# Dense embedding: three column products from VectorE to GpSimd, an upper triangle for the products of h, and longer loop bodies

**Profiler page.** One profiled execution on the slowest core, in us unless ns is written; L12 is line 12 of the kernel. 1 busy time (PEld: TensorE's weight loads), 2 busy tenths in 40 slices (PEclk: granted clock), 3 DMA queues, 4 the chain that ended last, 5 costly groups with the idle time before them and its releaser, 6 DMA issues. The chain is left out here.

```text
span 4548.8 us, 78009 instructions
## 1 busy us (share of the span) xinstructions
PE 3707.0 (81%) x17865; PEld 2882.7 (63%) x17865; DVE 3273.1 (72%) x12026; ACT 2531.9 (56%) x7221; POOL 2720.8 (60%) x3451
## 2 busy tenths in 40 slices
PE   7888288887887867777774888888799997999997
PEld 2366177776776755555553666666677774776665
DVE  7999298998998945555553777777588894665655
ACT  0155177777777832222222654555599994655554
POOL 0077487776776757777776776777200006777775
PEclk9999699998999976666666998999899997999998
DMA  1033388777777744444443333343166654333442
GB/s 32 16 98 97 56 266 261 249 250 236 248 251 238 254 116 127 129 128 126 128 119 102 112 113 103 109 114 114 65 216 225 220 206 122 101 110 111 116 115 79
DMA packets 504853, 668.77 MB, mean 147 GB/s; under 512 B 120294, under 2 KB 378912, under 8 KB 504552
## 3 DMA queue, kind: packets, MB, share of 16 engines
q1 hardware_dynamic: 410472, 436.66, 31.0%
q0 software_dynamic: 94080, 229.20, 17.4%
HBM read 330.69 MB, written 356.05 MB: 151 GB/s over the span
## 5 line engine op out<-in xcount | busy, mean ns | idle before, releaser
L1975 POOL DMA_INDIRECT g_src_rows<-x_rows,g_gather_idx x196 | 190.9, 974 | 562.3 <-DMA g_gather_idx<-lists 499.1
L1343 POOL DMA_INDIRECT dst_rows<-embed,gather_idx x392 | 389.9, 995 | 155.6 <-issue 118.6
L1343 POOL DMA_INDIRECT src_rows<-embed,gather_idx x392 | 379.1, 967 | 119.4 <-issue 116.1
L1546 ACT COPY carry<-ps_a 32x136 f32<-32x136 f32 x392 | 103.6, 264 | 600.3 <-PE ps_a L1645 592.5
L1057 PE MATMUL ps_hth<-r,rw 128*128 128x256 f32 x1564 | 364.7, 388 | 1.0 <-ACT rw L990 0.9
L1857 PE MATMUL n_ps_z<-n_wsum,n_hT 128*128 128x256 f32 x1564 | 353.6, 379 | 0.0
L1094 PE MATMUL ps_x<-w2c,e1T 128*128 128x256 f32 (+1 forms) x782 | 224.2, 437 | 154.9 <-DVE x L938 154.3
L1057 PEld LDWEIGHTS ps_hth<-r,rw 128*128 128x128 f32 x1564 | 308.2, 197 | 47.6 <-ACT rw L990 1.8
L1643 PE MATMUL ps_a<-vals,same_src 128*128 128x136 f32 x784 | 221.2, 371 | 127.2 <-ACT carry L1546 124.9
L1857 PEld LDWEIGHTS n_ps_z<-n_wsum,n_hT 128*128 128x128 f32 x1564 | 289.4, 190 | 35.5
L826 POOL TENSOR_SCALAR n<-e,nmean,rstd 128x128 f32<-128x128 f32 x391 | 169.6, 448 | 228.4 <-DVE rstd L895 228.2
(11 more groups left out here) (249 smaller groups left out, 10762.2 us busy)
## 6 DMA issues: line engine op xcount, KB each, us to landing
embed<-xt SPq DMA_DIRECT2D x194, 528.0 KB
embed<-e SPq DMA_DIRECT2D x194, 264.0 KB
x_rows<-x SPq DMA_DIRECT2D x97, 528.0 KB, 5.4
n_x_in<-x_rows SPq DMA_DIRECT2D x97, 528.0 KB
xt<-in_x_dram SPq DMA_DIRECT2D x97, 512.0 KB
out_dram<-n_o_sb SPq DMA_DIRECT2D x97, 512.0 KB
keys<-sorted_key_rows SPq DMA_DIRECT2D x98, 256.0 KB, 3.5
krow<-key_rows SPq DMA_DIRECT2D x49, 256.0 KB
```

What stands on the lines that cost most here:

```text
L1343: pool.indirect_dma_start(tile[:, slot, j, :], None, source[:, :], bass.IndirectOffsetOnAxis(idx[:, islot, kind, j:j + 1], 0)).then_inc(lo ...
```

**Old kernel.**

| | before |
|---|---|
| time, median of 3 | 4541.63 us (4532.46 to 4558.52) |
| the profiled execution | 4550.62 us, its span 4548.8 us |
| PE, DVE, ACT, POOL busy over the span | 81%, 72%, 56%, 60% |
| dense embedding, 1050 to 1600 us: PE, DVE, ACT, POOL busy | 459, 494, 435, 391 us of 550 |
| second edge attention, 2560 to 3180 us: the same | 546, 473, 349, 459 us of 620 |
| dense GCN, 3180 to 3700 us: the same | 472, 420, 459, 29 us of 520 |

**Reference program.**

```python
h = jnp.maximum(_layernorm(x, axis=-1), 0.0)
x = x + graph_transformer(h, edge_index, ...)   # embeds = h @ W_P + b + W_pos, two gt_layer, @ inv_w + inv_b
h = jnp.maximum(_layernorm(x, axis=-1), 0.0)
x = x + gcn(h, edge_index, ...)
# gcn:
H = l2_normalize_rows(h)
XW = H @ W_gcn
z_local = segment_sum(XW[src] * norm[:, None], dst) + b_gcn   # with self loops, norm = dinv[src]*dinv[dst]
HtH = H.T @ H                                                 # 256 x 256
z_global = beta / n * (H @ HtH @ W_V)
out = l2_normalize_rows(relu(z_local + z_global))
```

**Patch.** In the dense embedding GpSimd makes k, kn and w: k is written straight into its column of the row, the copy of k goes, and this block moves ahead of the addition of the bias to xt. VectorE keeps the reciprocal that k starts from. The lower-left 128x128 block of HᵀH is not computed any more, in the dense embedding and in the second edge attention; at the start of the dense GCN one transpose and one copy fill it in from the upper right. All loops of dense stages go from 8 steps to 40 in a body (80 steps looped), those of edge stages from 8 to 16 (32 steps looped).

```diff
@@ dense_embed
+    TURN = 40
@@ GpSimd, after the block of L and before that of Z
+                g, mg = s - H, m - H
+                if exists(g):
+                    p, n = shape(g)
+                    at, p2 = (m - 2) % 4, mg % 2
+                    row = x2[0:p, mg % 4, 0:n, :]
+                    pace(pool, pool_passed, inv_ready, g + 1)
+                    pool.tensor_tensor(row[:, :, W], inv[0:p, p2, 0:n], rstd[0:p, at, SX2, 0:n], ALU.mult).then_inc(k_ready, 1)
+                    pool.tensor_copy(row[:, :, W + 4], aux[0:p, 1, bass.ds(g * G, n)]).then_inc(dv_ready, 1)
+                    pace(pool, pool_passed, k_ready, g + 1)
+                    pool.tensor_tensor(kn[0:p, p2, 0:n], row[:, :, W], aux[0:p, 0, bass.ds(g * G, n)], ALU.mult).then_inc(kn_ready, 1)
+                    pool.tensor_tensor(row[:, :, W + 1], nmean[0:p, at, SX2, 0:n], row[:, :, W], ALU.mult).then_inc(b_ready, 1)
+                    pace(pool, pool_passed, kn_ready, g + 1)
+                    pace(pool, pool_passed, rw_ready, g - 1)
+                    pool.tensor_tensor(w[0:p, p2, 0:n], kn[0:p, p2, 0:n], row[:, :, W], ALU.mult).then_inc(w_ready, 1)
+                    pace(pool, pool_passed, dv_ready, g + 1)
+                    pace(pool, pool_passed, b_ready, g + 1)
+                    pool.tensor_tensor(row[:, :, W + 2], row[:, :, W], row[:, :, W + 4], ALU.mult)
+                    pool.tensor_tensor(row[:, :, W + 3], row[:, :, W + 1], row[:, :, W + 4], ALU.mult).then_inc(row_ready, 1)
@@ GpSimd, after the block of Z
-                    pace(pool, pool_passed, k_ready, g + 1)
-                    pool.tensor_copy(row[:, :, W], k[0:p, mg % 2, 0:n])
...
@@ VectorE
                     dve.reciprocal(inv[0:ph, hs, 0:nh], nrm[0:ph, hs, 1, 0:nh]).then_inc(inv_ready, 1)
...
-                    dve.tensor_tensor(k[0:ph, hs, 0:nh], inv[0:ph, hs, 0:nh], rstd[0:ph, (m - 2) % 4, SX2, 0:nh],
-                                      ALU.mult).then_inc(k_ready, 1)
...
-                    dve.tensor_tensor(kn[0:ph, hs, 0:nh], k[0:ph, hs, 0:nh], aux[0:ph, 0, bass.ds(gh * G, nh)],
-                                      ALU.mult).then_inc(kn_ready, 1)
...
-                    dve.tensor_tensor(w[0:ph, hs, 0:nh], kn[0:ph, hs, 0:nh], k[0:ph, hs, 0:nh], ALU.mult).then_inc(w_ready, 1)
...
-            run_steps(dve, step, STEPS - 1, LO, HI, UN)
+            run_steps(dve, step, STEPS - 1, LO, HI, TURN)
@@ TensorE (alike in the second edge attention)
-                            o = pe.matmul(ps_hth[:, h, :], rw[0:p, mg % 2, j, h * P:(h + 1) * P], r[0:p, mg % 4, j, :],
+                            o = pe.matmul(ps_hth[:, h, h * P:], rw[0:p, mg % 2, j, h * P:(h + 1) * P],
+                                          r[0:p, mg % 4, j, h * P:],
@@ edge_attention, edge_gcn
-    UN, LO, HI = 8, 13, 45
+    TURN, LO, HI = 16, 13, 45
@@ dense_gcn
-    UN, LO, HI = 8, 8, 88
+    TURN, LO, HI = 40, 8, 88
...
+            dve.wait_ge(hth_turned, 1)
+            dve.tensor_copy(c["hth"][:, 1, 0:P], ps_h[:, 0, 0, 0, :]).then_inc(hth_ready, 1)
...
+            pe.transpose(ps_h[:, 0, 0, 0, :], c["hth"][:, 0, P:], c["ident"][:, :]).then_inc(hth_turned, 1)
+            pe.wait_ge(hth_ready, 1)
```

More of the change, by code:

```diff
@@ L677, in dense_embed @@
         inv = sb("inv", [P, 2, G])
-        k = sb("k", [P, 2, G])
         kn = sb("kn", [P, 2, G])
@@ L728, in dense_embed @@
         b_ready = sem("b_ready")
+        dv_ready = sem("dv_ready")
         row_ready = sem("row_ready")
@@ L795, in _ @@
             load(1, 1)
-            run_steps(sp, step, STEPS, LO, HI - UN, UN)
+            run_steps(sp, step, STEPS, LO, HI - TURN, TURN)
             for stores in (e0_stored, e1_stored, x2_stored):
@@ L842, in step @@
                     pool.tensor_copy(e0[0:p, mg % 4, 0:n, D], aux[0:p, 1, bass.ds(g * G, n)]).then_inc(e0_aux, 1)
[L844 to L848, removed]
-                    pace(pool, pool_passed, k_ready, g + 1)
-                    pool.tensor_copy(row[:, :, W], k[0:p, mg % 2, 0:n])
[L851 to L857, removed]
+            run_steps(pool, step, STEPS, LO, HI, TURN)
         @block.vector
@@ L906, in step @@
                     need(dve, nmax_ready, gh + 1)
+                    need(dve, k_ready, gh - 1)
                     dve.reciprocal(inv[0:ph, hs, 0:nh], nrm[0:ph, hs, 1, 0:nh]).then_inc(inv_ready, 1)
@@ L909, in step @@
                     need(dve, rstd_ready, s)
-                if exists(gh):
-                    need(dve, inv_ready, gh + 1)
-                    need(dve, row_ready, gh - 1)
-                    dve.tensor_tensor(k[0:ph, hs, 0:nh], inv[0:ph, hs, 0:nh], rstd[0:ph, (m - 2) % 4, SX2, 0:nh],
-                                      ALU.mult).then_inc(k_ready, 1)
-                if exists(gh):
-                    need(dve, k_ready, gh + 1)
-                    dve.tensor_tensor(kn[0:ph, hs, 0:nh], k[0:ph, hs, 0:nh], aux[0:ph, 0, bass.ds(gh * G, nh)],
-                                      ALU.mult).then_inc(kn_ready, 1)
-                if exists(gh):
-                    need(dve, kn_ready, gh + 1)
-                    need(dve, rw_ready, gh - 1)
-                    dve.tensor_tensor(w[0:ph, hs, 0:nh], kn[0:ph, hs, 0:nh], k[0:ph, hs, 0:nh], ALU.mult).then_inc(w_ready, 1)
                 g, mg = s - M, m - M
@@ L975, in _ @@
             dve.wait_ge(aux_loaded, 64)
-            run_steps(dve, step, STEPS - 1, LO, HI, UN)
+            run_steps(dve, step, STEPS - 1, LO, HI, TURN)
             need(dve, hth_mm, NG + 1)
-            dve.tensor_copy(c["hth"][:, :, :], ps_hth[:, :, :])
+            dve.tensor_copy(c["hth"][:, 0, :], ps_hth[:, 0, :])
+            dve.tensor_copy(c["hth"][:, 1, P:], ps_hth[:, 1, P:])
         @block.scalar
@@ L1044, in step @@
                     o.then_inc(ss_ready, 1)
-            run_steps(act, step, STEPS, LO, HI, UN)
+            run_steps(act, step, STEPS, LO, HI, TURN)
         @block.tensor
@@ L1095, in step @@
                     o.then_inc(x2_mm, 1)
-            run_steps(pe, step, STEPS + 1, LO, HI, UN)
+            run_steps(pe, step, STEPS + 1, LO, HI, TURN)
 def unpack_lists(nc, c, t):
@@ L1334, in _ @@
             sp.wait_ge(cm_cleared, 1)
-            run_steps(sp, step, EG + SC - 3, LO, HI, UN)
+            run_steps(sp, step, EG + SC - 3, LO, HI, TURN)
         @block.gpsimd
@@ L1378, in step @@
                     gather(rrow, m % 8, table, 0, m % 8, r_loaded)
-            run_steps(pool, step, STEPS, LO, HI, UN)
+            run_steps(pool, step, STEPS, LO, HI, TURN)
             for k in range(4):
@@ L1530, in _ @@
             dve.wait_ge(cleared, 2 if last else 1)
-            run_steps(dve, step, END, LO, HI, UN)
+            run_steps(dve, step, END, LO, HI, TURN)
             if last:
                 need(dve, hth_mm, EG)
-                dve.tensor_tensor(c["hth"][:, :, :], c["hth"][:, :, :], ps_hth[:, :, :], ALU.add)
+                dve.tensor_tensor(c["hth"][:, 0, :], c["hth"][:, 0, :], ps_hth[:, 0, :], ALU.add)
+                dve.tensor_tensor(c["hth"][:, 1, P:], c["hth"][:, 1, P:], ps_hth[:, 1, P:], ALU.add)
         @block.scalar
@@ L1611, in _ @@
             act.preload_act_table_set("natural_log_exp_and_others")
-            run_steps(act, step, EG + (H if last else E), LO, HI, UN)
+            run_steps(act, step, EG + (H if last else E), LO, HI, TURN)
         @block.tensor
@@ L1651, in step @@
                         for h in range(2):
-                            o = pe.matmul(ps_hth[:, h, :], rw[:, mg % 2, j, h * P:(h + 1) * P], r[:, mg % 2, j, :],
+                            o = pe.matmul(ps_hth[:, h, h * P:], rw[:, mg % 2, j, h * P:(h + 1) * P],
+                                          r[:, mg % 2, j, h * P:],
                                           start=isinstance(g, int) and g == 0 and j == 0 and h == 0,
@@ L1689, in step @@
                     o.then_inc(kv_mm, 1)
-            run_steps(pe, step, EG + (T if last else C), LO, HI, UN)
+            run_steps(pe, step, EG + (T if last else C), LO, HI, TURN)
 def dense_gcn(nc, c, t):
-    UN, LO, HI = 8, 8, 88
+    TURN, LO, HI = 40, 8, 88
     B, V, M, Z, Q, O = 0, 1, 2, 3, 4, 5
@@ L1729, in dense_gcn @@
             "hT_ready", "z_mm", "zb_ready", "z_ready", "ss_ready", "nrm_ready", "nmax_ready", "inv_ready", "o_ready"))
+        hth_turned, hth_ready = sem("gcn_hth_turned"), sem("gcn_hth_ready")
         block = ctx.enter_context(nc.Block())
@@ L1759, in _ @@
                 load(g, g)
-            run_steps(sp, step, NG + 1 + O, LO, HI, UN)
+            run_steps(sp, step, NG + 1 + O, LO, HI, TURN)
             for k in range(4):
@@ L1801, in step @@
                     o.then_inc(o_ready, 1)
-            run_steps(dve, step, NG + 1 + O, LO, HI, UN)
+            run_steps(dve, step, NG + 1 + O, LO, HI, TURN)
         @block.scalar
@@ L1835, in step @@
                     nc.scalar.activation(nrm[0:p, q2, 0:n], ss[0:p, q2, 0:n], ACT.Sqrt).then_inc(nrm_ready, 1)
```

(14 more changed lines are left out.)

**Estimate beforehand.** VectorE was taken to bound the dense embedding. Moved products 88 us, fewer loop turns 42 us and other stages 10 us, less 1 us for the extra transpose, made 139 us less: 4402 us, range 4350 to 4475.

**Outcome.** The edit cost 1.1% of the run time.

The changed kernel takes 4597.05 us (median of 4 runs, 4593.18 to 4599.34) against 4546.01 us before: 1.0111 times as long, with a 95% interval of 1.0082 to 1.0139. It is 1.1% slower, where 139 us less was forecast.

A forecast was written before the change was run, and what follows sets the result against it.

The forecast's parts named there:

- 130 us were counted: Dense embedding: 88 us for the products moved off VectorE and 42 us for fewer loop turns.
- The step that said that the triangle costs and gains nothing: Dense embedding and second edge attention: the triangle frees TensorE, which does not end these stages last; no gain counted.
- The step that took 1.5 us off VectorE in each step of the dense embedding and counted 0.9 us of it: Dense embedding: VectorE loses k, kn and w, 1.5 us a step; 0.9 us counted over 98 steps, 88 us.
- The estimate of about 9 us a step for GpSimd's own chain: Dense embedding: GpSimd's added operations, with waits on its own results, make its chain 9 us a step.
- The starting point: Dense embedding before the change: 73 steps in 800 us, 10.96 us each; a loop turn costs 5.2 us.
- The turn of the loop, counted as eight times 5.2 us, or 42 us: Dense embedding: ten loop turns become two, each costing VectorE 5.2 us of waits; 42 us gained.
- The 10 us counted for the turns of all other stages: Stages outside the dense embedding: 10 us gained in all, including fewer turn waits in the second attention.
- The strongest way to end slower, by a late w: Dense embedding: late w delays ScalarE, rw and standard deviations; 11.8 us a step, about 4580 us; slower overall 0.05.

**Why the prediction was wrong.**

**The main cause.** The kernel got slower because the upper triangle took columns from TensorE in the second edge attention, and TensorE answered with half its clock for much more of the stage. The stage went from 833 to 899 us, its granted clock from 0.94 to 0.81. With the wide products put back in that stage alone, the changed kernel took 4527 us instead of 4597, the stage 822 us, at 0.94. With the triangle put into that stage alone, the kernel before took 4632 us (1.0159 times as long, 1.0127 to 1.0191), the stage 918 us, at 0.80. In all four kernels with the triangle there the clock lay between 0.78 and 0.81; in all four without it, between 0.93 and 0.97.

Against the forecast there are two misses. The second attention became 66 us longer, where the triangle was counted at nothing; the dense embedding became 30 us shorter, where 130 us were counted. Taking either cause away was enough to end below the kernel before: 4527 us with the wide products in the second attention, 4498 us with the negated means of the dense embedding (`nmean`) made by ScalarE.

**The step that said that the triangle costs and gains nothing, since TensorE does not end the stage last.** The first half of it held at the old clock: GpSimd's issuing of indirect transfers set the pace, with 21.1 us of 640 spent waiting for finished rows. After the change it waited 89.8 us for them. The step left out that TensorE's clock is not fixed. The windows view in stretches of 4 us (busy time and number of matmuls, granted clock, DMA share, GB/s) shows the changed kernel and then the one with the wide products put back:

```profile
2600.00:2604.00 4.00, 3.37 (x11) 0.68 0.26 59
2604.00:2608.00 4.00, 4.00 (x12) 0.50 0.55 158
2608.00:2612.00 4.00, 4.00 (x15) 0.54 0.52 157
2612.00:2616.00 4.00, 3.48 (x22) 1.00 0.28 86
2616.00:2620.00 4.00, 3.06 (x20) 1.00 0.28 60
2620.00:2624.00 4.00, 3.38 (x13) 0.74 0.57 158
```

```profile
2600.00:2604.00 4.00, 4.00 (x22) 1.00 0.45 117
2604.00:2608.00 4.00, 3.48 (x23) 1.00 0.65 200
2608.00:2612.00 4.00, 3.26 (x17) 1.00 0.22 80
2612.00:2616.00 4.00, 3.50 (x17) 1.00 0.21 51
2616.00:2620.00 4.00, 4.00 (x25) 1.00 0.59 149
2620.00:2624.00 4.00, 3.48 (x22) 1.00 0.58 178
```

1.00 is 2.4 GHz and 0.50 is 1.2 GHz. In every group of edges TensorE works through four short blocks, and each needs the carry of the last, which ScalarE hands on. The timeline of TensorE shows two waits for it in a group, first in the kernel before and then in the changed kernel, where the clock falls (in brackets the wait before):

```profile
2586.24 1.13 PE L1652 MATMUL ps_hth<-r,rw 128*128 128x256 f32 x4
2588.08 0.50 PE L1643 MATMUL ps_a<-vals,same_src 128*128 128x136 f32 x2 [0.71 <-ACT carry L1546]
...
2590.47 0.50 PE L1643 MATMUL ps_a<-vals,same_src 128*128 128x136 f32 x2 [0.41 <-ACT carry L1546]
```

```profile
2616.94 0.49 PE L1642 MATMUL ps_a<-carry,carry_to 32*128 32x136 f32 x2
2617.37 0.92 PE L1649 MATMUL ps_hth<-r,rw 128*128 128x256 f32 x4
2619.23 0.50 PE L1640 MATMUL ps_a<-vals,same_src 128*128 128x136 f32 x2 [0.94 <-ACT carry L1543]
2619.66 0.49 PE L1642 MATMUL ps_a<-carry,carry_to 32*128 32x136 f32 x2
2620.08 0.92 PE L1649 MATMUL ps_hth<-r,rw 128*128 128x256 f32 x4
2621.62 0.55 PE L1640 MATMUL ps_a<-vals,same_src 128*128 128x136 f32 x2 [0.62 <-ACT carry L1543]
2622.10 0.82 PE L1642 MATMUL ps_a<-carry,carry_to 32*128 32x136 f32 x2
2622.85 1.65 PE L1649 MATMUL ps_hth<-r,rw 128*128 128x256 f32 x4
```

The four products of h took 1.13 us before the change; the triangle makes them 0.92 us. The difference goes into the wait for the carry, 0.94 and 0.62 us where it was 0.71 and 0.41, and not into progress: from one of these blocks to the next it is 2.39 us before and after. Then the clock falls, and the same four take 1.65 us. The useless half block had kept TensorE fed. In the dense embedding the same cut did not lower the clock: from 700 to 1400 us it was 1.00 with the triangle and nmean on ScalarE, and 0.99 in the kernel before with longer bodies alone. So the triangle does not lower the clock everywhere; that it does so here through the waits for the carry is read from these rows, and no run tested the waits alone. The Trainium skill, page "TensorE: Matmul & The Clock Gate", section "What's actually happening", says that TensorE's clock has two levels, 1.2 and 2.4 GHz, and that how busy it has lately been decides between them. The runs agree: there are stretches at 0.50 and at 1.00, and in the second attention the mean falls when columns are taken away.

**The step that took 1.5 us off VectorE in each step of the dense embedding and counted 0.9 us of it.** The products did leave VectorE, and GpSimd made them for 0.2 us each. But their block now stands ahead of GpSimd's 2.36 us addition of the bias, so that addition starts later, just as VectorE comes to negate the means:

```profile
1102.82 2.35 POOL L860 TENSOR_TENSOR xt<-xt,bias 128x1024 f32<-128x1024 f32 x1
1103.10 2.09 DVE L966 TENSOR_SCALAR nmean<-mv 128x16 f32<-128x16 f32 x1
```

The addition ends at 1105.17 us, and nmean at 1105.19 us. Its median rose from 175 to 2114 ns; the three products had cost 1.19 us a step together. The settled step went from 9.66 us (the kernel before, between turns of its loop) to 10.41 us. With nmean made by ScalarE the step is 9.11 us and the stage 926 us instead of 1036; with the addition in four pieces of 730 ns nmean took 445 ns, the step 9.28 us and the stage 943 us. VectorE's statistics do not stretch beside the addition: in the kernel before it ran from 1100.29 to 1102.66 us, and four statistics over 256 elements that started at 1100.48 us took 1.40 us, as four do elsewhere. The Trainium skill, page "SBUF — State Buffer", section "SBUF: two separate sides", says that VectorE and GpSimd share one pair of ports, that it goes to whichever comes first for its whole instruction, and that only some forms of VectorE's instructions ask for it. The trace agrees in the pair of end times above.

The sign of it was in the trace of before: w, kn and k have one shape, and took 498, 335 and 358 ns in the mean, but w took 161 ns at its shortest and 2.26 us at its longest. Part of what the prediction booked as VectorE's work was VectorE waiting for GpSimd: with the longer bodies alone w took 190 ns in the mean. The estimate of about 9 us a step for GpSimd's own chain was close (9.11 and 9.28 us; with the addition in four GpSimd waited for VectorE 0.7 us of 700). The starting point was too high: less the prediction's own 5.2 us a turn its step was 10.3 us, and the settled one measured 9.66. So even without the collision a step gets 0.38 us shorter (addition in four) or 0.55 us (nmean on ScalarE, which takes that work from VectorE too), not 0.9, and the triangle of this stage is in both figures. As built, the stage is 52 us longer than with the longer bodies alone (1036 against 983 us).

**The turn of the loop, counted as eight times 5.2 us, or 42 us.** Right in kind, but sized at half of what it measured: with the longer bodies alone the dense embedding took 82 us less, 10 us for each turn saved. Of the 11.5 us that one turn added in the trace, 5.6 us are visible issue waits; the rest comes in the steps behind it, where the engines are out of step and w meets GpSimd's addition. The longer bodies alone made the kernel 0.9826 times as long as before (0.9776 to 0.9877); the rest of the change gave that back and more. The 10 us counted for the turns of all other stages did not show: with the longer bodies alone the first edge attention took 814.4 us instead of 813.2 and the two GCN stages 1289.4 instead of 1286.6.

**The strongest way to end slower, by a late w.** ScalarE did come to wait for w, 101.8 us of 800 in the changed kernel. That was not the cause: with nmean out of the way the step fell to 9.11 us with w made where the change makes it. That the 4580 us given for this case lie near the measured 4597 us is chance.

**Both causes together.** With the wide products back in the second attention and nmean on ScalarE, the changed kernel took 4413 us, 0.9686 of the kernel before (0.9661 to 0.9712). That lies 11 us from the forecast of 4402 us, but by luck: the turns gave more and the move less than was counted. What stays open: the triangle inside the dense embedding was not run by itself, so its share in that stage is not known; the products on GpSimd were not run behind the addition of the bias, where they might miss nmean; no other work was put in the place of the columns of the second attention. With the longer bodies and the wide products the second attention took 812, 822 and 830 us in three kernels, against 833 before, so a gain of the bodies there is not shown.

**What to carry to other kernels.**

Before work is taken from TensorE, look at the granted clock of that stage: if short blocks wait on another engine in each group, fewer columns can mean a slower clock, as here (0.94 to 0.81), and what looked like waste may pay for itself. When an operation is moved or added ahead of a long GpSimd instruction, look at which small VectorE instruction the long one now lies over; a mean far above the shortest duration of the same shape is the sign of such a meeting. What a loop's turn costs is read from the length of the steps behind it, not from the issue wait alone.

**What was not expected of the hardware.**

A negation of 16 elements for each partition took up to 2.33 us beside a GpSimd instruction of 2.36 us, while statistics over 256 elements beside the same instruction stayed at 410 ns. A loop's turn cost 5.2 us of visible waits and 10 us of stage (82 us for eight turns). And 128 columns less in one of two products (0.92 against 1.13 us for four matmuls) made a stage 66 to 85 us longer.
